# Sparse attention: summing weighted values on VectorE and forming scores three sequences ahead

## The diff under test

The scores get a tenth column of zeros per head, so that one maximum and one subtraction cover it. Eight of the weighted values are added in pairs on VectorE, four by four, and the last two are joined by one instruction, so that five products are left to TensorE. Scores, products and deviations run one sequence further ahead, the projection runs four ahead, and the two tiles of scores stand apart in TensorE's order. VectorE takes five of the nine offsets of the first two sequences instead of four of the first; GpSimd issues its loads after the second sequence's products. The diff, cut:

```diff
-FIRST_ON_POOL = 5
+FIRST_ON_POOL = 4
...
-        score = ps_score[:, 0:TILES * NO * H].rearrange("p (t o h) -> p t o h", t=TILES, o=NO)
+        score = ps_score[:, 0:TILES * NW * H].rearrange("p (t o h) -> p t o h", t=TILES, o=NW)
...
-                             (xt[:, 0:L], d_x[:, 0:L])):
+                             (xt[:, 0:2 * L], d_x[:, 0:2 * L])):
...
-                    if i < FIRST_ON_POOL or not (isinstance(b, int) and b == 0):
+                    if i < FIRST_ON_POOL or not (isinstance(b, int) and b <= 1):
...
-                if isinstance(b, int) and b == 0:
+                if isinstance(b, int) and b == 1:
                     for name, dst, top_row in later:
                         select(name, dst, top_row)
                     load_high(d_w1[:, SHARED * HC * P:], d_w2[:, SHARED * HC * D:])
...
-            pipelined(pool, [(ln_scale, 0), (products, 3), (early_low_weights, 0)])
+            pipelined(pool, [(ln_scale, 0), (products, 4), (early_low_weights, 0)])
...
-            pipelined(act, [(evacuate, 3), (exps, 2), (shared_early, 0), (for_router, 0), (to_features, 0), (w_high, 2)])
+            pipelined(act, [(evacuate, 4), (shared_early, 0), (w_high, 2), (for_router, 0), (to_features, 0), (exps, 3)])
...
+            def first_products(b):
+                dve.wait_ge(qk_out, b + 1)
+                dve.wait_ge(score_ready, b)
+                for i in range(FIRST_ON_POOL, NO):
+                    last = dve.tensor_tensor(prod[:, i, OFFSETS[i]:], qt[:, OFFSETS[i]:], kt[:, 0:L - OFFSETS[i]], ALU.mult)
+                last.then_inc(first_prod, 1)
...
-                dve.tensor_reduce(rowmax[:, :, :], sv, AX.X, ALU.max).then_inc(max_raw, 1)
-                dve.wait_ge(max_raw, b + 1)
-
-                dve.tensor_scalar(rowmax[:, :, :], rowmax[:, :, :], 0.0, None, ALU.max).then_inc(max_ready, 1)
+                dve.tensor_reduce(rowmax[:, :, :], sv, AX.X, ALU.max).then_inc(max_ready, 1)
                 dve.wait_ge(max_ready, b + 1)
-                dve.tensor_scalar(dev[:, :, NO, :], rowmax[:, :, :], -1.0, None, ALU.mult)
-                dve.tensor_tensor(dev[:, :, 0:NO, :], score,
-                                  rowmax[:, :, None, :].to_broadcast([P, TILES, NO, H]),
+                dve.tensor_tensor(dev[:, :, :, :], score,
+                                  rowmax[:, :, None, :].to_broadcast([P, TILES, NW, H]),
                                   ALU.subtract).then_inc(dev_ready, 1)
...
+            def sum_near(b):
+                dve.wait_ge(y_ready, 5 * b + 4)
+                dve.tensor_tensor(yt[:, 0:4, :], yt[:, 0:4, :], yt[:, 4:8, :], ALU.add).then_inc(y_summed, 1)
+
+            def weigh_far(b):
+                s = OFFSETS[8]
+                far, rest = (ps_cast[0][:, side * L:(side + 1) * L] for side in range(2))
+                dve.wait_ge(cast_ready, 5 * b + 5)
+                dve.tensor_tensor(yt[:, 8, s:], far[:, s:], vt[:, bass.ds(b * L, L - s)], ALU.mult).then_inc(y_far, 1)
+                dve.wait_ge(y_far, b + 1)
+                dve.scalar_tensor_tensor(yt[:, 9, :], rest, vsum[:, bass.ds(b, 1)], yt[:, 8, :],
+                                         ALU.mult, ALU.add).then_inc(y_ready, 1)
...
-            pipelined(dve, [(bind(weigh, (0, 1)), 1), (normalise, 0), (deviations, 2), (bind(weigh, (2,)), 1),
-                            (divide_weights, 2), (bind(weigh, (3, 4)), 1), (w_low, 2), (logits, 0), (residual, 1)])
+            pipelined(dve, [(residual, 0), (bind(weigh, (0, 1)), 1), (only_at(lambda: first_products(1), 1), 3), (divide_weights, 2), (moments, 0),
+                            (bind(weigh, (2,)), 1), (bind(weigh, (3,)), 1), (sum_near, 1), (scale_rows, 0),
+                            (weigh_far, 1), (deviations, 3), (w_low, 2), (logits, 0)])
...
-            def output(b, i):
-                if i == 0:
-                    pe.wait_ge(z_ready, b)
-                pe.wait_ge(y_ready, 5 * b + i + 1)
-                for o in (2 * i, 2 * i + 1):
-                    last = pe.matmul(ps_o[:, 0:L], wa[:, 3, :], yt[:, o, :], start=(o == 0), stop=(o == NW - 1))
-                if o == NW - 1:
-                    last.then_inc(o_ready, 1)
+            def output(b):
+                pe.wait_ge(z_ready, b)
+                pe.wait_ge(y_summed, b + 1)
+                for o in range(4):
+                    pe.matmul(ps_o[:, 0:L], wa[:, 3, :], yt[:, o, :], start=(o == 0), stop=False)
+                pe.wait_ge(y_ready, 5 * b + 5)
+                pe.matmul(ps_o[:, 0:L], wa[:, 3, :], yt[:, 9, :], start=False, stop=True).then_inc(o_ready, 1)
...
-            pipelined(pe, [(bind(cast, 0), 1), (bind(cast, 1), 1), (bind(scores, 0), 2), (turn_sum, 0), (shared_early, 0),
-                           (project, 3), (bind(scores, 1), 2), (bind(output, 0), 1), (bind(cast, 2), 1),
-                           (bind(output, 1), 1), (bind(cast, 3), 1), (turn_rows, 0), (bind(output, 2), 1),
-                           (bind(cast, 4), 1), (turn_weights, 2), (bind(output, 3), 1), (router, 0),
-                           (bind(output, 4), 1)])
+            pipelined(pe, [(bind(cast, 0), 1), (bind(cast, 1), 1), (turn_sum, 0), (shared_early, 0),
+                           (bind(scores, 0), 3), (project, 4), (bind(cast, 2), 1), (bind(cast, 3), 1), (bind(scores, 1), 3),
+                           (bind(cast, 4), 1), (turn_weights, 2), (turn_rows, 0), (output, 1), (router, 0)])
```

More of the change, by code:

```diff
@@ L335, in build @@
         prod_ready, rstd_ready = sems("prod_ready rstd_ready")
-        (max_raw, max_ready, dev_ready, den_part, den_ready, rden_ready, wn_ready, wlo_ready, y_ready,
+        zero_score, y_summed, y_far = sems("zero_score y_summed y_far")
+        (max_ready, dev_ready, den_part, den_ready, rden_ready, wn_ready, wlo_ready, y_ready,
          z_ready, stat_ready, mv_ready, var_ready, xn_ready, logit_ready) = sems(
-            "max_raw max_ready dev_ready den_part den_ready rden_ready wn_ready wlo_ready y_ready "
+            "max_ready dev_ready den_part den_ready rden_ready wn_ready wlo_ready y_ready "
             "z_ready stat_ready mv_ready var_ready xn_ready logit_ready")
@@ L395, in _ @@
                     (digits[:, :], d_const[:, C["digits"][0]:C["digits"][1]]), (b2_raw[:, :], d_b2),
-                    (xt[:, L:], d_x[:, L:])):
+                    (xt[:, 2 * L:], d_x[:, 2 * L:])):
                 sp.dma_start(dst, src).then_inc(loaded, 16)
@@ L594, in evacuate @@
                 act.wait_ge(prod_ready, b)
-                if isinstance(b, int) and b == 1:
-                    act.wait_ge(first_prod, 1)
+                if isinstance(b, int) and b in (1, 2):
+                    act.wait_ge(first_prod, b)
                 act.activation(qt[:, :], ps_qk[:, 0:L], ACT.Identity, bias=cols[:, 0:1])
@@ L829, in _ @@
             dve.memset(ones[:, :], 1.0).then_inc(ones_set, 1)
+            dve.memset(score[:, :, NO, :], 0.0).then_inc(zero_score, 1)
             dve.memset(yt[:, :, :], 0.0).then_inc(setup, 1)
             dve.wait_ge(setup, 3)
[L832 to L835, removed]
+            def first_products(b):
[4 more added lines that the diff above has]
+                last.then_inc(first_prod, 1)
+            first_products(0)
             dve.wait_ge(loaded, 7 * 16)
@@ L844, in deviations @@
                 sv = score.rearrange("p t o h -> p t h o")
+                dve.wait_ge(zero_score, 1)
                 dve.wait_ge(score_ready, b + 1)
-                dve.tensor_reduce(rowmax[:, :, :], sv, AX.X, ALU.max).then_inc(max_raw, 1)
-                dve.wait_ge(max_raw, b + 1)
-                dve.tensor_scalar(rowmax[:, :, :], rowmax[:, :, :], 0.0, None, ALU.max).then_inc(max_ready, 1)
+                dve.tensor_reduce(rowmax[:, :, :], sv, AX.X, ALU.max).then_inc(max_ready, 1)
                 dve.wait_ge(max_ready, b + 1)
-                dve.tensor_scalar(dev[:, :, NO, :], rowmax[:, :, :], -1.0, None, ALU.mult)
-                dve.tensor_tensor(dev[:, :, 0:NO, :], score,
-                                  rowmax[:, :, None, :].to_broadcast([P, TILES, NO, H]),
+                dve.tensor_tensor(dev[:, :, :, :], score,
+                                  rowmax[:, :, None, :].to_broadcast([P, TILES, NW, H]),
                                   ALU.subtract).then_inc(dev_ready, 1)
@@ L885, in weigh @@
                         w = ps_cast[i % 2][:, (o % 2) * L:(o % 2 + 1) * L]
[L886 to L890, removed]
-                    last.then_inc(y_ready, 1)
+                        s = OFFSETS[o]
+                        last = dve.tensor_tensor(yt[:, o, s:], w[:, s:], vt[:, bass.ds(b * L, L - s)], ALU.mult)
+                    last.then_inc(y_ready, 1)
+            def sum_near(b):
[9 more added lines that the diff above has]
+                                         ALU.mult, ALU.add).then_inc(y_ready, 1)
             def logits(b):
@@ L1297, in project @@
             def project(b):
-                if not isinstance(b, int) or b > 3:
```

(13 more changed lines are left out.)

## What the kernel has to compute

```python
q = (x @ Wq.T + bq).reshape(Bx, Lx, H, dh)
k = (x @ Wk.T + bk).reshape(Bx, Lx, H, dh)
v = (x @ Wv.T + bv).reshape(Bx, Lx, H, dh)
raw = jnp.einsum('blhd,bmhd->bhlm', q, k)
scores = jnp.where(mask, raw, 0.0) / scale
attn = jax.nn.softmax(scores, axis=-1)
out = jnp.einsum('bhlm,bmhd->blhd', attn, v).reshape(Bx, Lx, Dx)
return out @ Wo.T + bo
```

## Baseline

| what | before |
|---|---|
| median of 3 runs | 787.67 us (784.22 to 788.96) |
| the profiled execution: own time | 778.82 us |
| its span in the trace | 777.1 us |
| TensorE busy (PE) | 691.2 us, 89% |
| TensorE weight loads (PEld) | 505.5 us, 65% |
| VectorE busy (DVE) | 506.7 us, 65% |
| ScalarE busy (ACT) | 375.2 us, 48% |
| GpSimd busy (POOL) | 240.5 us, 31% |
| chain that ended last | PE 45%, issue 22%, DVE 21%, ACT 6%, POOL 4% |

### Its profile

How to read it: one execution, slowest core, us unless ns; L and a number is a source line. 1 busy time by engine, 2 the same in 40 slices (tenths; PEclk the granted TensorE clock), 3 DMA queues, 4 the chain that set the end, 5 groups by cost and what they waited for, 6 DMA issues and landing times.

```text
span 777.1 us, 14815 instructions
## 1 busy us (share of the span) xinstructions
PE 691.2 (89%) x5284; PEld 505.5 (65%) x5284; DVE 506.7 (65%) x1154; ACT 375.2 (48%) x608; POOL 240.5 (31%) x379
## 2 busy tenths in 40 slices
PE   8999999797999998688988778988998988889994
PEld 5688888575777775456655545655565555667773
DVE  3576776675788989766774435454654565769886
ACT  1212211533777674466757534454345435566662
POOL 6534532522000003555654322433333343000001
PEclk8999999989999999999999979999999998999998
DMA  8600000000000003200000000000000000000000
GB/s 311 233 1 1 0 0 1 0 2 0 1 1 0 1 1 116 101 2 2 0 0 1 1 1 2 2 3 0 0 0 0 2 1 1 1 0 15 8 14 22
DMA packets 6225, 16.44 MB, mean 21 GB/s; under 512 B 1360, under 2 KB 4256, under 8 KB 5024
## 3 DMA queue, kind: packets, MB, share of 16 engines
q1 hardware_dynamic: 4736, 7.98, 2.9%
q0 software_dynamic: 1440, 7.80, 2.7%
HBM read 14.80 MB, written 1.05 MB: 20 GB/s over the span
## 4 chain that ended last, share of the span: by engine, by line
PE 45%; issue 22%; DVE 21%; ACT 6%; POOL 4%; DVEq 0%; ACTq 0%; POOLq 0%; DMA 0%; SPq 0%
PE psum L1322 4%; PE psum L1635 3%; ACT probs L704 2%; PE psum L1741 2%; DVE head_max L1214 2%; PE psum L1486 2%; PE psum L1487 2%; PE psum L1488 2%; PE psum L1358 2%; PE psum L1503 2%; PE psum L1505 2%; PE psum L1504 2%; PE psum L1744 2%; POOL probs L531 2%; DVE reach L1025 2%
## 5 line engine op out<-in xcount | busy, mean ns | idle before, releaser
L468 POOL TENSOR_TENSOR rstd<-var,half 128x2 f32<-128x2 f32 (+1 forms) x40 | 30.6, 764 | 323.5 <-DVE var L932 286.0
L531 POOL TENSOR_SCALAR_AFFINE_SELECT probs<-probs 128x512 f32<-128x512 f32 x128 | 82.4, 668 | 79.7 <-ACT probs L704 79.6
L704 ACT ACTIVATE probs<-psum 128x768 f32<-128x768 f32 x128 | 97.6, 812 | 14.5 <-PE psum L1620 12.5
L1080 DVE TENSOR_TENSOR h_gated<-h_act,psum 128x1024 f32<-128x1024 f32 x64 | 78.0, 1219 | 28.2 <-ACT h_act L672 18.0
L716 ACT ACTIVATE packs<-psum 128x512 fp32r<-128x512 f32 x64 | 37.4, 601 | 85.5 <-PE psum L1597 85.5
L1087 DVE TENSOR_TENSOR h_lo<-h_gated,h_hi 128x1024 fp32r<-128x1024 f32 x64 | 78.0, 1219 | 0.5 <-ACT h_hi L681 0.4
L681 ACT ACTIVATE h_hi<-h_gated 128x1024 fp32r<-128x1024 f32 x64 | 68.0, 1063 | 20.6 <-PE psum L1505 17.5
L1213 DVE TENSOR_REDUCE head_max<-psum 128x2 f32<-128x256 f32 x64 | 26.9, 421 | 63.4 <-PE psum L1744 63.2
L1503 PE MATMUL psum<-h_hi,down_hi 128*128 128x512 f32 x128 | 51.9, 405 | 3.6 <-DVE h_lo L1087 3.6
L457 POOL TENSOR_TENSOR prod<-qt,kt 128x256 f32<-128x256 f32 (+8 forms) x68 | 46.3, 717 | 21.7 <-PE psum L1322 13.9
L1486 PE MATMUL psum<-x_hi,up_hi 128*128 128x512 f32 x128 | 50.9, 398 | 0.0
(11 more groups left out here) (273 smaller groups left out, 1592.8 us busy)
## 6 DMA issues: line engine op xcount, KB each, us to landing
rep<-d_const POOLq DMA_DIRECT2D x1, 2048.0 KB, 12.3
up_hi<-d_w POOLq DMA_DIRECT2D x2, 1024.0 KB, 10.5
down_hi<-d_w POOLq DMA_DIRECT2D x2, 1024.0 KB, 12.3
w_up<-d_w SPq DMA_DIRECT2D x1, 1280.0 KB, 9.2
w_down<-d_w SPq DMA_DIRECT2D x1, 1280.0 KB, 12.7
w_up<-d_w SPq DMA_DIRECT2D x1, 1024.0 KB, 4.7
w_down<-d_w SPq DMA_DIRECT2D x1, 1024.0 KB, 7.4
d_out<-xn SPq DMA_DIRECT2D x8, 128.0 KB, 1.8
```

What stands on the lines that cost most here:

```text
L531: last = pool.affine_select(out=blocks, in_=blocks, compare_op=ALU.is_ge, fill=0.0, base=0, pattern=[[0, 4], [1, P]], channel_multiplier=-1)
L704: act.activation(probs[:, r % 2, 2 * pair:2 * pair + 2, :], psum[:, 2 + 2 * pair:4 + 2 * pair, 0:3 * P], ACT.Exp, scale=(LINE_SCALE, SCALE ...
L1080: dve.tensor_tensor(h_gated[:, u % 2, :, :], h_act[:, u % 2, :, :], bank[2 + u % 2][:, None, :].to_broadcast([P, HC, W]), ALU.mult).then_i ...
```

## Expected

A ring of scores, projection, casts and products was to bound each attention pass at 13.1 us. Six to seven passes losing about 1.6 us win 10 us; less 1 us for filling and emptying, 787.7 - 9 gives about 778.5 us, range 770 to 787.

## On the chip

New time over old: 1.0107, so slower.

The changed kernel is slower: a median of 794.80 us against 784.18 us in 20 runs of each, and a ratio of 1.0107 to the time before, with an interval of 1.0077 to 1.0138, which is some 8 us. Four runs of the changed kernel lay over 1.5% above its fastest and are left out of this ratio, which is why the two medians stand farther apart than the ratio. The profiled execution after has a span of 788.4 us, that of before 777.1 us.

The account below looks back on a forecast made before the run.

Parts of the forecast that it names:

- passes that were counted and did not come: Sparse attention: some six to seven passes were to run at the shorter rate, winning 10 us.
- The prediction's way to the other side: GpSimd's work stretches VectorE's long addition; pass stays near 14.7 us, about 797 us; slower by over 1%: chance 0.09.
- the term for the extra filling and emptying: Ends of the sparse attention: one more filling pass, partly returned, and an emptying pass without scores, charged 1 us.
- The gain per pass: Steady sparse attention: a pass of 14.7 us should lose about 1.6 us, to 13.1 us.
- A ring: Steady pass: first score tile, projection, two casts, second tile, products, first tile again; about 12.9 us, say 13.1.
- the forecast of 12: VectorE in a steady pass: with the 1.22 us addition and two small maximum steps gone, about 12 us needed.

## Review

### Why the prediction was wrong

The prediction was 778.5 us, 9 us less than before: a pass of 13.1 us instead of 14.7 over six to seven passes, 10 us, less 1 us for one more filling and emptying pass. The kernel became 1.07% slower, about 8 us. In the traces, where it is 11.3 us slower, nearly all of the 20 us between forecast and outcome is accounted for: 9.4 for filling and emptying, 7.4 for the last pass, and 2.9 for passes that were counted and did not come.

- **The main cause of the slowdown** is a collision that the prediction saw in the wrong place. In the last pass VectorE's long addition, both operands in buffers, met GpSimd's subtraction of 128x2048 and took 5.10 us instead of 1.22; behind it TensorE sat idle for 5.6 us and went on at half its clock, and the pass took 24.6 us instead of 17.2. With the subtractions moved out of its way alone, the kernel stood at 1.0025 of the time before instead of 1.0107: 6.4 of the 8 us. With the subtractions in place and the addition taken out (all ten products on TensorE), the last pass took 17.6 us. The prediction's way to the other side was just this stretching, but beside the products in every full pass, at 797 us; that this figure, 1.2% up, lies near the measured 1.07% is chance. In the full passes the addition took 1.22 or 1.23 us each time, since it stands ahead of the products; the products are not the only work of GpSimd, and the subtractions of the end were not looked at. The Trainium skill, "SBUF — State Buffer", section "Who interferes with whom", says that a VectorE instruction with two inputs from SBUF contends with a GpSimd instruction that reads SBUF, and that the second one to issue waits out the first; the trace agrees: the addition ended 1.1 us after the subtraction, and a multiply-add of 128x32 took 3.46 us instead of 0.19 when it met the moved subtraction, ending with it.
- **The step that was wrong by itself** is the term for the extra filling and emptying: "I charge 1 us". From the maximum of the last sequence to its first cast it took 16.8 us instead of 7.9, and the filling 1.5 us more: 10.4 us together, not 1. The extra pass has no scores and no products, but VectorE was busy in it for 9.07 us, TensorE waited for it for 2.8 us at a stretch, and the output products ran at half clock; so it took 13.0 us, as long as a full one. Filling TensorE's waits with spare products left it at 12.9 us, its output products still at half clock; what it would take at full clock is open. That the new order and depth lose by themselves is shown by the kernel with them and all ten products on TensorE: its attention ended at 158.5 us in the trace, 12.8 later than before.
- **The gain per pass was right in size.** A pass of 13.1 us was forecast, and the five full passes took 65.7 us, 13.1 each. But only five passes count, so that 7.1 us were won and not 10.
- **The reason given for it held in one of the five passes**, so the right size was in part luck. A ring was to set the pass: first score tile, projection, casts, second score tile, GpSimd's products, and the first tile again. In a pass of 12.6 us the scores did wait 0.51 us for the products. In the other four they did not; in one of them the products ended 1.5 us ahead of the scores that follow. There TensorE's own work set the pass, at a clock that fell: the granted clock was 1.00 in the full passes before and 0.75 to 0.94 after, with TensorE at 1.2 GHz from the last cast into the output products (87.0 to 90.3 us in one pass) and shown busy without a gap for 7 us ahead of the fall. It is likely, though not shown by a run, that the clock took most of what five products fewer should have brought. With ten products in the changed order, two passes took 14.0 and 14.1 us at full clock; with five, the same two took 13.4 and 13.5 us at 0.88. That is 0.6 us saved, where ten records would take 2.8 us at the 1.11 us for four records of before (an estimate). The Trainium skill, "TensorE: Matmul & The Clock Gate", section "What's actually happening", tells of the same two levels and makes them follow from how busy the engine has been; the trace agrees on the levels, but the fall came in passes in which TensorE is shown busy for 13.25 of 13.5 us. What lowers the clock in this order and not in the old one is open: five spare products per sequence did not raise it (0.92 to 0.93 over the span, 0.92 to 0.94 without them) and cost some 22 us.
- **VectorE was overrated.** It was to need about 12 us of a pass; it was busy for 10.1, and 10.7 before. The addition cost 1.22 us, but the two small maximum steps that went had taken 0.98, which the forecast of 12 does not take off, and the subtraction of the weights, no longer beside the products, took 0.45 us instead of 0.99.

Without the collision the change is about even: 7.1 us won in five passes, 10.4 us lost in filling and emptying by the trace, and 0.25% slower by the time. With both kernels' subtractions put one pass later the two took 792.47 and 792.21 us, which agrees, within wide intervals.

### What to carry to other kernels

When work moves to VectorE with both operands in buffers, look for every GpSimd instruction of the whole stretch that could be under way then, above all the rare long ones at the ends: one such meeting cost 6.4 us, nearly all of the 7.1 that five steady passes won. A small step with one operand in a buffer was held up too, for 1.44 us instead of 0.17, so two operands are not the only sign. A pipeline one step deeper pays at its ends, 10.4 us here; with eight sequences the extra pass has to be priced from the chain of dependences in it, not from the work that it lacks. And work taken off TensorE is worth its time only as long as the clock holds.

### What had not been expected of the hardware

The wait of an instruction for the other engine shows as its own length, not as idle time: 5.10 us for an addition of 1.22, 3.46 us for a step of 0.19. VectorE's busy time in the last pass was therefore 12.62 us, against 8.77 with the subtractions moved, though the work was the same, and only a comparison with the same line in other passes gives it away. TensorE's clock fell to half in passes in which it is shown busy for 13.25 of 13.5 us, and five spare products per sequence did not raise it.
